# Cross-attention and a quantised feed-forward layer on one core: later queries transposed four batches at a time and spread by transfers inside SBUF

## The chip, the cores and the metric

The kernel runs on one core of a Trainium2 chip. The metric is the device time of one execution in microseconds. A core has a matrix engine (TensorE, PE in the profile), a vector engine (VectorE, DVE), an activation engine (ScalarE, ACT), GpSimd (POOL) and SyncE (SP), which here only starts transfers. Each engine executes its own instructions in order; engines wait for each other through semaphores.

## What is computed

For each of 32 batches of 128 tokens by 128 channels, in float32:

```python
x = x + xattn(ctx_2048, layernorm(x), b, itok)   # 16 heads of 8 channels
x = x + ffn(layernorm(x), w_gate, w_up, w_down)

# xattn: logits = Q K^T + b; keys at or past seq_len get -1e12; softmax over keys; weights V
# ffn:   bitlinear(silu(bitlinear(x, w_gate)) * bitlinear(x, w_up), w_down), inner width 512
# bitlinear: activations rounded to 8 bits per row, weights to -1, 0, 1
```

The context is 32 x 128 x 256: keys in the first 128 channels, values in the other 128.

## The kernel before, in words

The work on a batch is cut into some 35 stages, each one instruction or a short run of them on one engine. Each engine has a function `step(t)` that lists its stages in a fixed order written out by hand; `t.run(stage, -k)` in step s does the stage for batch s - k. So the engines run as a software pipeline over 32 batches, and a stage's offset says how many steps it lags. Steps of different engines carry the same number without being simultaneous: they are tied by the semaphores alone.

For one batch the stages are, in order of data:

- DVE `stats1_of`, `mean1_of` (L879, L885), for each second batch `neg_mean1` (L891); POOL `vare1_of`, `rstd1_of` (L364, L372), also for two batches at once.
- POOL `q_norm` (L384) normalises x and writes it into `q_apart`, a tile of four blocks. In block j only head j of each group of four heads stands, at its place; all else stays zero. PE `q_turn` (L667) transposes the four blocks into one PSUM bank, and ACT `q_out` (L524) copies the bank to `qT`: 128 channels by 4 x 128, zero-padded, so that one matmul per group of heads gives the scores of four heads.
- PE `k_turn` (L679), ACT `k_out` (L516).
- PE `score` (L690): four matmuls, one for each group of heads and bank, eight instructions in the trace. ACT `weigh` (L533): exp over 2048 columns. PE `sum_keys` (L713): 32 instructions, values beside a column of ones. ACT `sums_of` (L542), PE `sums_turn` (L728), DVE `denom_of`, `attn_of`, `x1_of` (L897, L902, L909): the attention result added to x.
- DVE `stats2_of`, `mean2_of` (L916, L925), POOL `xc_of`, `vare2_of`, `rstd2_of` (L414, L400, L408), DVE `x_peak_of`, `x_amp_of`, `x_inv_of`, `gate_scale`, `prod_scale`, `x_factor`, POOL `x_round` (L423): the second norm and the 8-bit rounding.
- PE `xq_turn` (L739), ACT `xqT_out` (L550), PE `project_gate` (L747), `project_up` (L759), ACT `tanh_of` (L559), DVE `silu_of` (L970), `h_product` (L980), `h_peak_of` (L986), `h_amp_of` (L992), `h_factor` (L998), `out_scale` (L1004), POOL `h_round` (L432).
- PE `hq_turn` (L772), ACT `hqT_out` (L567), PE `down` (L784, L785), DVE `finish` (L1012), SP `store` (L308).

Four PSUM banks hold the scores. The other four are shared: `outs` by the sums and the turned h, `turned` by the turned sums, the turned keys and the down product, `gates` by the turned x and the gate product, `ups` by the turned queries and the up product. The waits that keep two users of a bank apart are at the head of the PE stages.

At the start SP loads x and the context in five chunks (2, 2, 4, 8 and 16 batches), ACT the weights; the weights are summed, scaled and transposed between the first batches (`w_sum_of`, `w_scales`, `w_scale`, `w_turn`, `w_out`, `w_column_sums`). PE does 56 unread products first and 8 after each of the first two query transposes (L809). At the end `range_of` (L1017 to L1025) tests the softmax denominators; only if they are out of range a second, slower loop over all batches runs (`guarded`). With this data it does not run.

## Time and profile before

| what | value |
|---|---|
| median of 3 runs | 175.76 us (175.52 to 175.90) |
| the profiled execution | 175.24 us |
| its span, first to last instruction | 173.5 us |
| PE / DVE / ACT / POOL busy | 148.0 / 145.2 / 133.2 / 107.6 us |
| mean granted TensorE clock | 0.965 of full speed |
| score matmuls (L690), first and last start | 12.1 and 147.4 us |

The span is what the trace shows; 1.74 us of the execution lie outside it. Busy time counts an instant once however many instructions of the engine overlap in it, so the sum of an engine's durations can exceed its busy time. What an instruction costs a full engine is the distance from its start to the next one's start.

### The profile page before, as it was taken

The numbers are of one execution on the slowest core, as the hardware profiler recorded it, in microseconds if no ns is written. First come the engines' busy times: TensorE is split into PE (matmuls) and PEld (weight loads), VectorE is DVE, ScalarE is ACT, GpSimd is POOL, SyncE is SP. The second block draws the span as 40 slices with busy tenths as digits, with TensorE's granted clock in tenths as the row PEclk, the third lists the DMA queues.
The fourth block names the chain that finished last, engine by engine and source line by source line (L and its number), as shares of the span: only waits on it lengthen the run. The fifth ranks groups of instructions, "written<-read, shape, count | busy, mean of one in ns | idle before, by whom it ended". The sixth has DMA issues, their size and how long they took to land.

```text
span 173.5 us, 6183 instructions
## 1 busy us (share of the span) xinstructions
PE 148.0 (85%) x1949; PEld 92.1 (53%) x1979; DVE 145.2 (84%) x677; ACT 133.2 (77%) x235; POOL 107.6 (62%) x273
## 2 busy tenths in 40 slices
PE   1978897899999999999999999999999998864621
PEld 1954564455555555555555555555555554442310
DVE  2446755899999999999999998989898889899941
ACT  1178888888988888899999999888888888743300
POOL 6157556667676767676767676768686555446210
PEclk9999999999999999999999999999999999999655
DMA  1999991000000000000000000000000000000100
GB/s 31 281 322 335 308 335 35 6 0 17 19 15 19 17 19 17 19 17 21 15 19 15 21 15 21 15 21 15 21 15 19 15 15 21 15 21 17 30 15 21
DMA packets 12945, 9.60 MB, mean 55 GB/s; under 512 B 1008, under 2 KB 12272, under 8 KB 12912
## 3 DMA queue, kind: packets, MB, share of 16 engines
q1 hardware_dynamic: 11424, 8.39, 16.3%
q10 hardware_dynamic: 1488, 0.80, 1.6%
q8 instruction: 17, 0.28, 0.7%
q14 instruction: 16, 0.13, 0.3%
HBM read 7.09 MB, written 2.10 MB: 53 GB/s over the span
## 4 chain that ended last, share of the span: by engine, by line
PE 55%; issue 13%; DVE 7%; ACT 3%; POOL 1%; ACTq 0%; DVEq 0%; POOLq 0%
PE scores L690 17%; PE outs L713 12%; PE ups L667 7%; PE outs L772 5%; PE ups L759 4%; PE turned L728 3%; PE turned L679 3%; PE turned L784 3%; DVE h L980 2%; PE gates L739 1%; ACT qT L524 1%; DVE h_peak L986 1%; POOL hr L432 1%; PE turned L785 1%; DVE x_all L1012 1%
## 5 line engine op out<-in xcount | busy, mean ns | idle before, releaser
L533 ACT ACTIVATE probs<-scores,bias_all 128x2048 f32<-128x2048 f32 x32 | 63.1, 1970 | 14.5 <-PE scores L690 9.7
L690 PE MATMUL scores<-qT,kT 32*128 32x512 f32 x256 | 36.5, 639 | 4.2
L713 PE MATMUL outs<-probs,v_ones 128*32 128x128 f32 x1024 | 34.6, 276 | 0.0
L423 POOL TENSOR_SCALAR xr<-xc,x_fac 128x128 f32<-128x128 f32 x32 | 11.8, 368 | 28.0 <-issue 24.8
L713 PEld LDWEIGHTS outs<-probs,v_ones 128*32 128x32 f32 x1024 | 26.0, 109 | 4.9 <-issue 2.1
L432 POOL TENSOR_SCALAR hr<-h,h_fac 128x512 f32<-128x512 f32 x32 | 22.1, 690 | 5.4 <-issue 3.8
L980 DVE SCALAR_TENSOR_TENSOR h<-ups,prod_s,silu_g 128x512 f32<-128x512 f32 x32 | 23.5, 735 | 0.5 <-issue 0.5
L559 ACT ACTIVATE tanh_g<-gates,gate_s 128x512 f32<-128x512 f32 x32 | 22.0, 688 | 0.5 <-remote 0.3
L986 DVE TENSOR_REDUCE h_peak<-h 128x1 f32<-128x512 f32 x32 | 21.6, 676 | 0.1
L970 DVE SCALAR_TENSOR_TENSOR silu_g<-tanh_g,gates 128x512 f32<-128x512 f32 x32 | 21.5, 671 | 0.0
L667 PE MATMUL ups<-ident_f,q_apart 128*128 128x128 f32 x128 | 20.1, 279 | 1.6 <-POOL q_apart L384 0.9
L524 ACT ACTIVATE qT<-ups 128x512 f32<-128x512 f32 x32 | 19.6, 612 | 1.2 <-PE ups L667 1.2
L408 POOL TENSOR_TENSOR rstd<-vare,half_power 128x1 f32<-128x1 f32 x32 | 17.3, 541 | 2.5
L384 POOL TENSOR_SCALAR q_apart<-x_all,neg,rstd 128x128 f32<-128x128 f32 x32 | 14.5, 453 | 6.5 <-PE ups L667 5.4
L567 ACT ACTIVATE hqT<-outs 128x256 f32<-128x256 f32 x32 | 12.8, 401 | 7.1 <-PE outs L772 7.0
L414 POOL TENSOR_SCALAR xc<-x_all,mean 128x128 f32<-128x128 f32 x32 | 11.9, 373 | 9.5 <-DVE mean L925 9.5
L772 PE MATMUL outs<-ident_h,hr 128*128 128x128 f16 x128 | 12.7, 223 | 5.2 <-POOL hr L432 3.6
L667 PEld LDWEIGHTS ups<-ident_f,q_apart 128*128 128x128 f32 x128 | 13.7, 141 | 5.4 <-issue 2.8
L897 DVE RECIPROCAL denom_all<-turned 128x16 f32<-128x16 f32 x32 | 8.2, 258 | 8.8 <-PE turned L728 7.4
L690 PEld LDWEIGHTS scores<-qT,kT 32*128 32x128 f32 x256 | 10.0, 183 | 9.6 <-issue 9.2
L784 PE MATMUL turned<-w_downT,hqT 128*128 128x128 f16 x128 | 13.0, 227 | 2.4 <-DVE x_all L909 1.5
L759 PEld LDWEIGHTS ups<-w_upT,xqT 128*128 128x128 bf16 x32 | 3.1, 96 | 21.7 <-issue 21.2
(92 smaller groups left out, 297.8 us busy)
## 6 DMA issues: line engine op xcount, KB each, us to landing
ctx_all<-in_ctx SPq DMA_DIRECT2D x1, 2048.0 KB, 15.1
result<-x_all SPq DMA_DIRECT2D x32, 64.0 KB, 1.5
ctx_all<-in_ctx SPq DMA_DIRECT2D x1, 1024.0 KB, 11.9
ctx_all<-in_ctx SPq DMA_DIRECT2D x2, 256.0 KB, 7.0
ctx_all<-in_ctx SPq DMA_DIRECT2D x1, 512.0 KB, 9.6
x_all<-in_x SPq DMA_DIRECT2D x1, 512.0 KB, 9.5
x_all<-in_x SPq DMA_DIRECT2D x2, 128.0 KB, 5.8
w_raw<-in_w_gate ACTq DMA_DIRECT2D x1, 256.0 KB, 6.9
```

The lines of the kernel that those rows point to most:

```text
L432: pool.tensor_scalar(hr[:, p, :], h[:, p, :], h_fac[:, p, :], HALF_ROUND, ALU.mult, ALU.add).then_inc(hr_done, 1)
L524: act.activation(qT[:, p, :], q_ps[:, :], ACT.Copy).then_inc(qT_done, 1)
L533: act.activation(probs[:, p, :, :].rearrange("p h q -> p (h q)"), scores[:, :], ACT.Exp, bias=bias_all[:, t.at(k)], scale=SCALE).then_inc( ...
L559: act.activation(tanh_g[:, p, :], gates[:, :], ACT.Tanh, scale=gate_s[:, p, :]).then_inc(tanh_done, 1)
L667: last = pe.transpose(q_ps[:, 128 * j:128 * (j + 1)], q_apart[:, p, 128 * j:128 * (j + 1)], ident_f[:, :])
L690: last = pe.matmul(scores[:, 512 * g:512 * (g + 1)], kT[rows, p, :], qT[rows, p, :], start=True, stop=True)
L713: last = pe.matmul(sums_ps[32 * c:32 * (c + 1), 128 * r:128 * (r + 1)], pair[:, 32 * i:32 * (i + 1)], probs[:, p, 2 * (4 * r + c) + i, :], ...
L772: last = pe.transpose(turned_h[:, c * 128:(c + 1) * 128], low[:, c * 128:(c + 1) * 128], ident_h[:, :])
L784: pe.matmul(down_ps, hqT[:, p, c, :], w_downT[:, c, :], start=(c == 0), stop=False)
L970: dve.scalar_tensor_tensor(silu_g[:, p, :], tanh_g[:, p, :], 1.0, gates[:, :], ALU.add, ALU.mult).then_inc(silu_done, 1)
L980: dve.scalar_tensor_tensor(h[:, p, :], ups[:, :], prod_s[:, p, :], silu_g[:, p, :], ALU.mult, ALU.mult).then_inc(h_done, 1)
L986: dve.tensor_reduce(h_peak[:, p, :], h[:, p, :], AX.X, ALU.max, apply_absolute_value=True).then_inc(h_peaked, 1)
```

## The change

- Batches 0 to 7 keep the old way of the queries (`run_first`). `qT` grows from 2 to 8 batches, so after the first eight all its padding is zero for good.
- From batch 8 on POOL `q_later` writes a plain normalised row block `q_n`; PE `four_turn` transposes four batches in four instructions (one per batch, where there were four) into the bank `ups`; ACT `four_out` copies the bank to `q_rows`; and SP `place_four` starts 16 transfers from SBUF to SBUF, one for each head, of 8 partitions x 4 batches x 512 bytes, which put the heads at their padded places in `qT`. `score` of batch 4n waits for all 16. There are six such fours (n = 2 to 7).
- The order of the stages in every `step`, and their offsets, are written anew: the queries of batch s are turned around the time at which batch s - 8 is scored.
- Bank users move: the turned keys share `ups` with the up product and the fours; the turned h and the down product share `turned` (with the first eight queries); the sums and the turned sums share `outs`. With them the waits at the head of the PE stages change.
- `range_of` comes one step later on DVE, now with `h_factor` of the last batch ahead of it.
- The slower loop gets stages and semaphores of its own for the first norm.

```diff
+FIRST_BATCHES = 8
...
+    def run_first(self, stage, k):
+        if self.has(k) and self.value(k) < FIRST_BATCHES:
+            stage(self, k)
...
+    def run_four(self, stage, k):
+        if self.has(k) and self.value(k) >= FIRST_BATCHES and self.side(k, 4) == 3:
+            stage(self, self.value(k) // 4)
...
+        q_n = sb("q_n", [128, 8, D])
+        q_rows = sb("q_rows", [128, 2, 4 * 128])
+        qT = sb("qT", [128, 8, PLACES * 128])
...
+        q_ps = turned
+        hq_ps = turned[:, 0:256]
+        down_ps = turned[:, 256:384]
         sums_ps = outs[:, 0:256]
+        tokens_ps = outs[:, 256:512]
         xq_ps = gates[:, 0:128]
+        k_ps = ups[:, 0:128]
+        four_ps = ups
...
+            def place_four(t, n):
+                sp.wait_ge(rows_out, n - 1)
+                sp.wait_ge(scored, 4 * n - 4)
+                for head in range(HEADS):
+                    rows = slice(HD * head, HD * (head + 1))
+                    sides, j = slice(4 * (n % 2), 4 * (n % 2) + 4), head % PLACES
+                    sp.dma_start(qT[rows, sides, 128 * j:128 * (j + 1)],
+                                 q_rows[rows, n % 2, :].rearrange("p (b q) -> p b q", b=4)).then_inc(placed[n % 2], 16)
...
+            def q_later(t, k):
+                b = t.value(k)
+                pool.wait_ge(rstd1_set, t.count(k) - FIRST_BATCHES)
+                pool.wait_ge(neg1_set, t.count(k) - FIRST_BATCHES)
+                if b // 4 >= 4:
+                    pool.wait_ge(four_turned, b // 4 - 3)
+                pool.tensor_scalar(q_n[:, t.side(k, 8), :], row(x_all, t, k), neg1[:, b:b + 1], rstd1[:, b:b + 1],
+                                   ALU.add, ALU.mult).then_inc(q_set, 1)
...
+            def four_out(t, n):
+                act.wait_ge(four_turned, n - 1)
+                if n >= 4:
+                    act.wait_ge(placed[n % 2], DMAS_OF_FOUR * (n // 2 - 1))
+                act.activation(q_rows[:, n % 2, :], four_ps[:, :], ACT.Copy).then_inc(rows_out, 1)
...
+            def four_turn(t, n):
+                pe.wait_ge(kT_done, 4 * n - 3)
+                pe.wait_ge(q_set, 4 * n - 4)
+                for i in range(4):
+                    last = pe.transpose(four_ps[:, 128 * i:128 * (i + 1)], q_n[:, 4 * (n % 2) + i, :], ident_f[:, :])
+                last.then_inc(four_turned, 1)
...
             def sum_keys(t, k):
...
+                if t.has(k - 1):
+                    pe.wait_ge(x1_done, t.count(k - 1))
...
             def project_up(t, k):
...
+                if t.has(k + 11) and t.side(k, 4) == 0:
+                    pe.wait_ge(rows_out, t.value(k) // 4 + 1)
+                elif t.has(k + 4):
+                    pe.wait_ge(kT_done, t.count(k + 4))
...
             def hq_turn(t, k):
...
+                if t.has(k - 1):
+                    pe.wait_ge(finished, t.count(k - 1))
```

The new orders, with SP's, POOL's, ACT's, PE's and DVE's in turn (stages done once are left out but for `range_of`):

```python
SP:   store -16, place_four (fours) 0
POOL: h_round -16, x_round -14, vare2_of -13, rstd1_of (first) -5, xc_of -13, q_norm (first) -7, rstd2_of -13,
      vare1_of (first) -4, v_beside_ones -10, vare1_later_of 0, rstd1_later_of -1, q_later -2
ACT:  weigh -8, xqT_out -11, sums_of -9, k_out -7, q_out (first) -6, tanh_of -11, four_out (fours) 0, hqT_out -13
PE:   score -8, project_up -12, down -14, sum_keys -9, xq_turn -11, k_turn -7, q_turn (first) -6, hq_turn -13,
      project_gate -11, sums_turn -9, four_turn (fours) 0
DVE:  x_inv_of -17, silu_of -18, x_factor -17, stats2_of -16, h_product -18, mean2_of -16, finish -20, stats1_of 0,
      h_peak_of -18, gate_scale -17, mean1_of 0, x_peak_of -16, denom_of -15, h_amp_of -18, prod_scale -17,
      attn_of -15, out_scale -19, x_amp_of -16, h_factor -18, x1_of -15, range_of in step 49
```

The orders before (same form):

```python
PE:   sum_keys -3, k_turn -1, xq_turn -5, q_turn 0, hq_turn -7, sums_turn -3, project_gate -5, score -1,
      project_up -5, down -7
ACT:  q_out 0, hqT_out -7, tanh_of -5, weigh -1, sums_of -2, k_out 0, xqT_out -4
DVE:  prod_scale -17, x_factor -16, x1_of -15, h_factor -18, silu_of -17, stats2_of -15, finish -19, mean2_of -15,
      h_product -17, stats1_of 0, x_peak_of -15, h_peak_of -17, x_amp_of -15, out_scale -18, denom_of -14,
      h_amp_of -17, x_inv_of -15, gate_scale -15, mean1_of 0, attn_of -14, range_of in step 48
```

## Rows read from the trace of the kernel before

**Rows 1.** Page, busy tenths in 40 slices of the span: PE, DVE, granted clock.

```profile
PE   1978897899999999999999999999999998864621
...
DVE  2446755899999999999999998989898889899941
...
PEclk9999999999999999999999999999999999999655
```

**Rows 2.** Windows: PE, weight load, DVE, ACT, POOL busy; clock, DMA share, GB/s.

```profile
60.00:80.00 20.00, 19.41 (x277) 11.83 (x278) 19.40 (x93) 17.73 (x31) 14.59 (x37) 1.00 0.06 18
...
100.00:120.00 20.00, 19.36 (x276) 12.09 (x280) 18.29 (x79) 18.04 (x32) 15.15 (x38) 1.00 0.07 19
```

**Rows 3.** Page, the chain that ended last, by line.

```profile
PE scores L690 17%; PE outs L713 12%; PE ups L667 7%; PE outs L772 5%; PE ups L759 4%; PE turned L728 3%; PE turned L679 3%; PE turned L784 3%; DVE h L980 2%; PE gates L739 1%; ACT qT L524 1%; DVE h_peak L986 1%; POOL hr L432 1%; PE turned L785 1%; DVE x_all L1012 1%
```

**Rows 4.** Timeline of PE, one step: start us, duration us, instruction.

```profile
59.27 1.14 PE L690 MATMUL scores<-qT,kT 32*128 32x512 f32 x8
...
60.95 1.08 PE L713 MATMUL outs<-probs,v_ones 128*32 128x128 f32 x32
...
62.37 0.63 PE L667 MATMUL ups<-ident_f,q_apart 128*128 128x128 f32 x4
62.91 0.38 PE L772 MATMUL outs<-ident_h,hr 128*128 128x128 f16 x4
...
63.67 1.14 PE L690 MATMUL scores<-qT,kT 32*128 32x512 f32 x8
```

**Rows 5.** Timeline of ACT behind the first score of rows 4.

```profile
60.53 1.97 ACT L533 ACTIVATE probs<-scores,bias_all 128x2048 f32<-128x2048 f32 x1 [0.46 <-PE scores L690]
...
62.40 0.37 ACT L542 ACTIVATE sums_sb<-outs 128x256 f32<-128x256 f32 x1
...
62.66 0.28 ACT L516 ACTIVATE kT<-turned 128x128 f32<-128x128 f32 x1
...
62.82 0.29 ACT L550 ACTIVATE xqT<-gates 128x128 bf16<-128x128 f32 x1
...
63.04 0.60 ACT L524 ACTIVATE qT<-ups 128x512 f32<-128x512 f32 x1
```

**Rows 6.** Timeline of DVE, one step with the first norm's statistics in it.

```profile
60.30 0.68 DVE L970 SCALAR_TENSOR_TENSOR silu_g<-tanh_g,gates 128x512 f32<-128x512 f32 x1
...
63.56 0.26 DVE L897 RECIPROCAL denom_all<-turned 128x16 f32<-128x16 f32 x1 [0.15 <-PE turned L728]
...
64.61 0.67 DVE L970 SCALAR_TENSOR_TENSOR silu_g<-tanh_g,gates 128x512 f32<-128x512 f32 x1
```

**Rows 7.** Timeline of DVE: x1 of batches 3, 30 and 31.

```profile
33.34 0.28 DVE L909 TENSOR_TENSOR x_all<-x_all,turned 128x128 f32<-128x128 f32 x1
...
152.23 0.28 DVE L909 TENSOR_TENSOR x_all<-x_all,turned 128x128 f32<-128x128 f32 x1
...
156.06 0.28 DVE L909 TENSOR_TENSOR x_all<-x_all,turned 128x128 f32<-128x128 f32 x1
```

**Rows 8.** The stores (L308): issue ns min/median/max, and time to landing.

```profile
L308 SPq DMA_DIRECT2D result<-x_all x32: 340/340/358, 39.2 to 169.9; - x32
...
DMA to landing us min/median/max: 1.5/1.5/3.6
```

**Rows 9.** Timeline of the start: loads back to back, last weight sum.

```profile
0.81 0.45 SPq L302 DMA_DIRECT2D x_all<-in_x  x1
...
1.31 0.46 SPq L303 DMA_DIRECT2D ctx_all<-in_ctx  x1
...
11.74 0.62 ACT L479 ACTIVATE w_size<-w_raw 128x512 f32<-128x512 f32 x1
```

**Rows 10.** Timeline of the end.

```profile
166.62 0.16 DVE L998 RECIPROCAL h_fac<-h_amp 128x1 f32<-128x1 f32 x1
166.69 0.33 DVE L1012 SCALAR_TENSOR_TENSOR x_all<-turned,out_s,x_all 128x128 f32<-128x128 f32 x1
...
167.72 0.61 PE L772 MATMUL outs<-ident_h,hr 128*128 128x128 f16 x4 [2.71 <-POOL hr L432]
```

More of the change, by code:

```diff
@@ L308, in store @@
                 sp.dma_start(out[t.at(k)].rearrange("b s d -> s b d"), x_all[:, t.at(k), :]).then_inc(stored, 16)
+            def place_four(t, n):
[6 more added lines that the diff above has]
+                                 q_rows[rows, n % 2, :].rearrange("p (b q) -> p b q", b=4)).then_inc(placed[n % 2], 16)
             def step(t):
[L311 to L313 removed]
+                t.run(store, -16)
+                t.run_four(place_four, 0)
+            run(step, 16)
             sp.wait_ge(stored, 16 * B)
@@ L686, in score @@
                 pe.wait_ge(kT_done, t.count(k))
-                pe.wait_ge(qT_done, t.count(k))
+                if t.value(k) < FIRST_BATCHES:
+                    pe.wait_ge(qT_done, t.count(k))
+                else:
+                    pe.wait_ge(placed[n % 2], DMAS_OF_FOUR * (n // 2))
                 for g in range(GROUPS):
                     rows = slice(ROWS * g, ROWS * (g + 1))
-                    last = pe.matmul(scores[:, 512 * g:512 * (g + 1)], kT[rows, p, :], qT[rows, p, :], start=True, stop=True)
+                    last = pe.matmul(scores[:, 512 * g:512 * (g + 1)], kT[rows, p, :], qT[rows, t.side(k, 8), :], start=True, stop=True)
                 last.then_inc(scored, 1)
@@ L787, in step @@
             def step(t):
-                t.once(w_turn_gate, 4)
-                t.run(sum_keys, -3)
-                t.run(k_turn, -1)
-                t.run(xq_turn, -5)
-                t.once(w_total_of, 2)
-                t.run(q_turn, 0)
-                t.once(between_first, 0)
-                t.once(between_first, 1)
-                t.run(hq_turn, -7)
-                t.once(w_column_sums, 4)
-                t.once(w_turn_down, 3)
-                t.run(sums_turn, -3)
-                t.run(project_gate, -5)
-                t.once(w_turn_up, 2)
-                t.run(score, -1)
-                t.run(project_up, -5)
-                t.run(down, -7)
+                t.run(score, -8)
+                t.run(project_up, -12)
+                t.run(down, -14)
+                t.once(w_turn_gate, 10)
+                t.run(sum_keys, -9)
+                t.run(xq_turn, -11)
+                t.run(k_turn, -7)
+                t.run_first(q_turn, -6)
+                t.once(between_first, 6)
+                t.once(between_first, 7)
+                t.run(hq_turn, -13)
+                t.run(project_gate, -11)
+                t.once(w_turn_down, 8)
+                t.once(w_total_of, 7)
+                t.run(sums_turn, -9)
+                t.once(w_turn_up, 8)
+                t.once(w_column_sums, 8)
+                t.run_four(four_turn, 0)
             def unread_products(n):
@@ L815, in _ @@
             unread_products(56)
-            run(step, 7)
+            run(step, 14)
             range_turn()
```

230 lines of the change are left out of this document (115 added, 115 removed).

## The prediction

> **What bounds the kernel now.** I read the busy slices first, then the windows, the chain, and last one step of each engine in the timeline. The slices show PE and DVE both at nine tenths or more from about 35 to 145 us, and the clock at full speed until the last 13 us [rows 1]. So totals cannot say which of the two is the bound. The windows sharpen it: PE is busy 19.4 of 20 us early and late, while DVE falls from 19.4 to 18.3 [rows 2], because the statistics of the first norm run 15 batches ahead of x1 and are over at half time. The pace does not change with DVE's load: x1 of batch 3 starts at 33.34 and that of batch 31 at 156.06, 122.7 us for 28 steps, 4.40 us each but for the last, 3.83 us, where PE has run out of queries and scores [rows 7]. The chain runs through PE's lines, the query transposes (L667) at 7% among them [rows 3]. PE sets the pace, with DVE close behind.
>
> **Queries off PE.** In a step of 63.67 - 59.27 = 4.40 us the four query transposes hold PE from 62.37 to 62.91, 0.54 us [rows 4]; in the steps in which they start sooner behind the xq transpose it is a little more, and I take 0.60. The 0.63 us of all four, not four times the duration of one, is what they cost. For 24 batches they go, and for each four of them one such group of four returns. PE alone could then go at 4.40 - 0.60 = 3.80 a step, plus 0.60/4 = 0.15 for the fours: 3.95.
>
> **ACT's copies.** A query copy takes 0.60 us [rows 5]; 24 go and 6 return, 11 us of ACT, which is not the bound. But score and exp form a round: from the start of the score to that of the exp 60.53 - 59.27 = 1.26 (0.12 of it the handover behind the score's end), to the next copy 1.87, xqT before the sums now 62.82 - 62.66 = 0.16, from the sums to the key copy 0.26, the copy 0.28 and a handover of 0.1, together 3.93 [rows 4, 5]. four_turn waits for that key copy, so it lies on this round with its 0.60: three steps of 3.93 and one of 4.53, 4.08 on average. four_out (0.60) stands behind tanh and ahead of hqT; project_up waits for it, but score comes first with 1.14 us, so I cost it at nothing; were that cover gone, it would cost 0.60 x 6 = 3.6 us.
>
> **DVE.** Nothing is removed. A step with the early statistics takes 64.61 - 60.30 = 4.31 us, 0.15 of it a wait [rows 6]: 4.16 of work. Without them it is 156.06 - 152.23 = 3.83 [rows 7]. The new order puts at least one instruction between dependent ones, as the old did, so I change neither figure.
>
> **New waits on PE.** sum_keys waits for x1 of the batch before, as the turned sums now lie in its bank; behind it stand xq, k, hq, gate and sums, and ACT waits for those. In the old step sum_keys follows the score at 60.95 - 59.27 = 1.68 us [rows 4]. The turned sums now come right ahead of a score, so x1, whose chain starts with a denom and ends 64.61 - 63.56 = 1.05 us later at the latest [rows 6], is done with 0.6 us to spare. hq_turn waits for finish of the batch before. That closes a round over DVE and PE: from denom to the end of finish about 3.0 us, an estimate: DVE's 3.83 [rows 7] less h_peak, x_peak and the small ones behind finish; then hq, the turned sums and the gate, 63.67 - 62.91 = 0.76 [rows 4], and two handovers of 0.12. Together 4.0 us. It is no longer than the others, but it has nothing to spare.
>
> **The pace, then.** Up to x1 of batch 16, with the statistics, DVE's 4.16 is the longest, and I take 4.20. After it the rounds of 4.08 and 4.0 meet DVE's 3.83, and I take 4.10. The 28 steps from batch 3 to 31 take 13 x 4.20 + 15 x 4.10 = 116.1 us in place of 122.7: 6.6 us less. The bounds are PE's 3.95 and DVE's 4.16 below (13 x 0.04 + 15 x 0.10, about 2 us better) and, above, 4.30 throughout, where each new wait costs 0.1 to 0.2.
>
> **POOL.** A query writes 0.45 us now; the plain form is like xr, a little less. POOL has 5 us of each 20 free [rows 2] and its queries run eight batches ahead. Nothing, if DVE keeps its lead; at the start it is in the next term.
>
> **SP and the transfers.** SP passes 16 more issues per four between two stores. A store of 64 KB takes SP 0.34 us and lands after 1.5 us [rows 8]; two loads are issued 0.50 us apart at the start, the second long before the first lands [rows 9]. So 16 issues take 16 x 0.34 = 5.4 to 16 x 0.50 = 8.0 us, and the last lands 1.5 us later. They begin some 1.1 us after score 4n - 4 starts (four_out must be done) and must be there at score 4n, four steps or 16.4 us later. 1.1 + 8.0 + 1.5 = 10.6 leaves 5.8 us. I cost them at nothing. The stores behind them wait up to 8 us, which matters to nobody, as the last four is placed long before the end. No row shows a transfer inside SBUF: its landing I bound by nothing and by 3.6 us, the slowest store [rows 8]; both leave room.
>
> The Trainium skill (DMA: Bandwidth & Descriptors, section Anatomy of one DMA) puts a fixed cost of about 2.0 us on each DMA of the GpSimd path; paid in full and in series it would be 32 us for 16, twice the room, an estimate by that page. What it would do here is the second rival.
>
> **Start.** ACT now sums the third weight (it starts at 11.74 and takes 0.62 us [rows 9]) ahead of key copy 0; the weights are scaled, turned and written in one PE step behind score 0, and POOL does all three scalings ahead of the values of batch 0. Followed with the old durations, score 0 comes 0.6 us late, x1 of batch 0 about 1 us, and since the old start has waits of its own that shrink, x1 of batch 3 comes 0.5 us late. The ends are 0 and +2.0. I take +0.5.
>
> **End.** In the old order h_factor of the last batch stands behind range_of: h_factor starts at 166.62 and hq at 167.72 [rows 10]. The new order frees it, but hq must now wait for finish of batch 30, which stays behind range_of at 166.69, 0.33 us long [rows 10]. hq can start at about 167.1: 0.6 us sooner. The ends are 0 and -1.0.
>
> **Sum.** +0.5 - 6.6 - 0.6 = -6.7 us against the profiled execution: span 173.5 to 166.8, and with the 1.7 us around it 168.5. The median of before lies 0.5 us above the profiled execution, so 169.0 against the median. I say 168.7, between the two.
>
> **Rivals.**
> - *The step stays near 4.30.* Several rounds of 3.9 to 4.2 us meet, and each late handover is passed on. For it: the old chain changes over to ACT's query copy now and then, although PE is nearly full [rows 3]. Against it: the new order leaves 0.6 us at x1. 28 x 4.30 = 120.4, 2.3 less, with the start and the end 172.8.
> - *The transfers come late.* If 16 transfers ran one after the other at a landing of 1.5 us each [rows 8], they would take 24 + 1.1 us against 16.4, 8.7 us late in each of six fours: 168.7 + 52 = 221. It decides from (16.4 - 1.1 - 1.5)/16 = 0.86 us per transfer. Against it: the loads overlap [rows 9].
> - *The shared banks set the pace* (slower). finish comes after h_product and the turned h behind finish, the gate behind the turned h, tanh and the sums behind the gate, and DVE's next denom behind those. The round is 4.0 us by my count. From 4.40 on nothing is left; at 4.50 it is 28 x 4.50 = 126.0, 3.3 more, or 178.4. For it: the old kernel kept finish off this path, and hq waited there for a copy only.
> - *The clock falls at the start*, where the weights' chain now leaves PE waits in one step: the end shows the cost, four transposes at 0.61 against 0.38 us [rows 4, 10]. A stretch of 4 to 8 us at half clock costs some 3 us: 171.7. Against it: the old start has waits too and keeps its clock [rows 1].
> - *DVE alone is the bound* and nothing is won: its 4.16 against 4.40 speaks against it, and 175.2 would need a DVE step longer than the trace has.
>
> **Numbers.** The forecast has 0.62, the step at 4.30 0.20, the clock 0.04, the banks 0.08, late transfers 0.03, no change 0.03. A measurement can tell about 0.2%, 0.35 us. So faster 0.86, within 0.2% 0.03, slower 0.11. The forecast's own range is 166.3 (pace 2 us better) to 171 (start +2.0); to hold 8 in 10 it reaches past the 172.8 of the first rival to 174.
>
> **What will show it.** Right: starts of L690's successors 4.2 us apart before the last statistics and 4.1 after; PE no longer at 97% in 100 to 120; DVE at 97% or more up to half time; a score step of 4.5 in each four; sixteen issues of under 0.5 us, landed 4 us or more before their score. Wrong: PE idle before the scores of batch 8, 12 and so on with a DMA as releaser; idle time before sum_keys or hq_turn with DVE as releaser and a step of over 4.3; a granted clock under 1.00 before 150 us; x1 of batch 3 after 35.5 us.

## The result and the profile after

The median fell from 175.64 us (175.49 to 175.90) to 173.38 us (172.53 to 173.71, four executions), a ratio of 0.986 with a 95% interval of 0.982 to 0.990. Forecast were 168.7 us and a range of 166 to 174. So the direction held and the time lies inside the range, but the gain is 2.3 us and not 6.7. The profiled execution took 173.15 us; its span is 171.2 against 173.5.

The page after, busy tenths of PE and DVE, granted clock and DMA, in 40 slices, to be laid beside [rows 1]:

```profile
PE   1947899979999999999999999999999999856641
...
DVE  2436656887999999999999989998999999998751
...
PEclk9999999999999999999999999999999999995555
DMA  1899992011001120112011201120113000000010
```

PE is as full as before, the clock now falls in the last four slices instead of the last three, and the DMA row shows the fours as ones and twos. The windows after (columns as in [rows 2]):

```profile
60.00:80.00 20.00, 19.67 (x275) 11.33 (x274) 19.80 (x102) 17.30 (x28) 14.96 (x38) 1.00 0.19 45
100.00:120.00 20.00, 19.55 (x275) 11.45 (x273) 18.21 (x86) 17.85 (x31) 13.25 (x35) 1.00 0.15 32
152.00:154.00 2.00, 0.58 (x6) 0.28 (x5) 2.00 (x13) 0.69 (x2) 0.82 (x2) 1.00 0.04 11
154.00:156.00 2.00, 1.39 (x7) 0.71 (x7) 2.00 (x10) 0.28 (x1) 1.31 (x4) 0.60 0.10 28
156.00:158.00 2.00, 1.20 (x7) 0.45 (x5) 1.52 (x7) 0.96 (x2) 0.97 (x2) 0.50 0.02 4
```

PE is still "busy" for 98% of the window from 60 to 80 us, although query transposes of 0.54 us a step are gone. That share will turn out to say nothing about what bounds the step. For the account of the time, x1 of batches 3 and 31, from DVE's timeline, against [rows 7]:

```profile
34.90 0.27 DVE L992 TENSOR_TENSOR x_all<-x_all,outs 128x128 f32<-128x128 f32 x1
...
152.72 0.27 DVE L992 TENSOR_TENSOR x_all<-x_all,outs 128x128 f32<-128x128 f32 x1
```

| stretch | before | after | difference | forecast |
|---|---|---|---|---|
| to x1 of batch 3 | 33.34 | 34.90 | +1.6 | +0.5 |
| its 28 steps to batch 31 | 122.7 | 117.8 | -4.9 | -6.6 |
| behind x1 of batch 31 | 17.4 | 18.5 | +1.0 | -0.6 |
| span | 173.5 | 171.2 | -2.3 | -6.7 |

Of the 4.4 us that are missing, 1.7 lie in the steps, 1.1 in the start and 1.6 in the end.

**The steps.** A step without a four takes 4.09 us and one with a four 4.53, early and late alike. 28 x 4.09 = 114.5; five fours lie in this stretch (the first one is ahead of x1 of batch 3) and add 5 x 0.44 = 2.2; one stall adds 1.1: 117.8. One step of PE and ACT, from the timeline of the kernel after:

```profile
119.28 1.14 PE L777 MATMUL scores<-qT,kT 32*128 32x512 f32 x8
...
120.54 1.97 ACT L614 ACTIVATE probs<-scores,bias_all 128x2048 f32<-128x2048 f32 x1 [0.51 <-issue]
...
122.41 0.27 ACT L631 ACTIVATE xqT<-gates 128x128 bf16<-128x128 f32 x1
...
122.49 0.38 PE L851 MATMUL turned<-ident_h,hr 128*128 128x128 f16 x4
122.56 0.39 ACT L623 ACTIVATE sums_sb<-outs 128x256 f32<-128x256 f32 x1
...
123.00 0.20 PEld L805 LDWEIGHTS outs<-ident_f,sums_sb 128*128 128x128 f32 x2 [0.18 <-ACT sums_sb L623]
...
123.37 0.31 PEld L777 LDWEIGHTS scores<-qT,kT 32*128 32x128 f32 x8 [0.17 <-issue]
```

From score to exp 1.26, to the xqT copy 1.87, to the sums copy 0.15, to the turned sums 0.44, to the next score 0.37: 4.09. This round, through exp and the sums copy, closes exactly. PE waits in it for ACT (0.18 us before L805), and the turned sums stand ahead of the score, which needs nothing from them. I call it the sums' round. DVE does not set the step: it is 4.09 both where DVE is busy 19.80 of 20 us and where it is busy 18.21.

**The stall** is in the step that holds the first hq turn. PE's and ACT's timeline:

```profile
36.97 0.60 PE L745 MATMUL turned<-ident_f,q_apart 128*128 128x128 f32 x4
...
37.79 0.62 ACT L598 ACTIVATE qT<-turned 128x512 f32<-128x512 f32 x1
38.55 0.38 PE L851 MATMUL turned<-ident_h,hr 128*128 128x128 f16 x4 [0.98 <-ACT qT L598]
...
39.30 1.14 PE L777 MATMUL scores<-qT,kT 32*128 32x512 f32 x8
```

The first hq turn has to wait until the query copy of batch 7 has left the bank `turned`; the gate and the sums stand behind it on PE. The wait is that for `qT_done` of all first batches at the head of `hq_turn`. The step from score 34.08 to score 39.30 is 5.22 us long.

**The end.** PE's, ACT's and DVE's timeline, against [rows 10]:

```profile
159.08 0.63 PE L824 MATMUL gates<-w_gateT,xqT 128*128 128x512 bf16 x1
...
160.46 0.69 DVE L1053 SCALAR_TENSOR_TENSOR silu_g<-tanh_g,gates 128x512 f32<-128x512 f32 x1 [0.86 <-ACT tanh_g L640]
...
162.34 0.59 PE L851 MATMUL turned<-ident_h,hr 128*128 128x128 f16 x4 [0.87 <-DVE x_all L1095]
...
165.46 0.58 PE L851 MATMUL turned<-ident_h,hr 128*128 128x128 f16 x4 [1.34 <-DVE x_all L1095]
...
167.28 0.35 DVE L1095 SCALAR_TENSOR_TENSOR x_all<-turned,out_s,x_all 128x128 f32<-128x128 f32 x1 [1.90 <-PE turned L860]
```

The clock is at 0.60 in the window 154 to 156 and at 0.50 (1.2 of 2.4 GHz) from then on. Before, it held 1.00 up to 160 us and was 0.84 in the window 160 to 162. In both kernels PE had done little just ahead of the fall: it was busy 0.58 of 2 us in 152 to 154 after, and 0.67 in this window before:

```profile
158.00:160.00 2.00, 0.67 (x6) 0.43 (x6) 2.00 (x12) 0.91 (x2) 0.94 (x4) 1.00 0.13 37
```

The gate matmul takes 0.63 us instead of 0.38, and hq waits for finish. The last finish starts 2.3 us earlier than before (169.55), where x1 of batch 31 had been 3.3 us earlier.

**The transfers.** The DMA row of the tile `qT`, and one four on SP's queue:

```profile
L352 SPq DMA_DIRECT2D qT<-q_rows x96: 685/686/1410, 30.9 to 126.9; - x96
```

```profile
65.55 11.63 SPq L352 DMA_DIRECT2D qT<-q_rows  x16
```

An issue takes SP 0.69 us, twice a store's 0.34 [rows 8], and sixteen take 11.6. Their score starts at 81.58, over four us after the last issue at 77.2, and no wait for a DMA stands before it.

### The profile page after: what moved, and what is told of

It reads as the page before. It is cut to its first block, busy times and chain, and to the rows that moved or that the text cites. A ratio compares the mean times of both kernels' runs of the same rounds, so it can differ in the third digit from the quotient of the medians.

```text
span 171.2 us, 6045 instructions
## 1 busy us (share of the span) xinstructions
PE 148.0 (86%) x1907; PEld 88.2 (51%) x1907; DVE 142.5 (83%) x677; ACT 125.9 (74%) x217; POOL 107.6 (63%) x273
## 4 chain that ended last, share of the span: by engine, by line
PE 64%; issue 13%; DVE 8%; ACT 6%; DMA 4%; POOL 2%; SPq 1%; DVEq 0%; ACTq 0%; POOLq 0%
PE scores L777 18%; PE outs L794 13%; PE turned L851 6%; PE outs L805 6%; PE gates L824 5%; DMA x_all<-in_x 4%; PE ups L838 4%; PE gates L816 3%; PE turned L859 3%; ACT probs L614 3%; PE ups L763 2%; PE ups L753 2%; DVE stats L955 1%; ACT xqT L631 1%; DVE x_all L1095 1%
## 5 line engine op out<-in xcount | busy, mean ns | idle before, releaser
L851 PE MATMUL turned<-ident_h,hr 128*128 128x128 f16 x128 | 13.1, 228 | 5.8 <-DVE x_all L1095 3.1
L980 DVE RECIPROCAL denom_all<-outs 128x16 f32<-128x16 f32 x32 | 8.2, 256 | 9.5 <-PE outs L805 8.8
L648 ACT ACTIVATE hqT<-turned 128x256 f32<-128x256 f32 x32 | 12.1, 378 | 5.0 <-PE turned L851 5.0
L467 POOL TENSOR_TENSOR vare<-mean,eps_col 128x1 f32<-128x1 f32 x32 | 6.1, 191 | 15.0 <-DVE mean L1008 15.0
L859 PEld LDWEIGHTS turned<-w_downT,hqT 128*128 128x128 f16 x128 | 9.8, 102 | 9.5 <-ACT hqT L648 6.5
L851 PEld LDWEIGHTS turned<-ident_h,hr 128*128 128x128 f16 x128 | 8.2, 100 | 11.0 <-issue 10.6
L805 PE MATMUL outs<-ident_f,sums_sb 128*128 128x128 f32 x64 | 13.6, 294 | 0.1
L824 PE MATMUL gates<-w_gateT,xqT 128*128 128x512 bf16 x32 | 12.8, 401 | 0.8 <-ACT xqT L631 0.4
L838 PE MATMUL ups<-w_upT,xqT 128*128 128x512 bf16 x32 | 12.9, 404 | 0.0
## 6 DMA issues: line engine op xcount, KB each, us to landing
ctx_all<-in_ctx SPq DMA_DIRECT2D x1, 1024.0 KB, 12.1
```

The source lines that it names most:

```text
L805: last = pe.transpose(tokens_ps[:, 128 * r:128 * (r + 1)], sums_sb[:, p, r, :], ident_f[:, :])
L838: pe.matmul(ups[:, :], xqT[:, p, :], w_upT[:, :], start=True, stop=True).then_inc(upped, 1)
L851: last = pe.transpose(turned_h[:, c * 128:(c + 1) * 128], low[:, c * 128:(c + 1) * 128], ident_h[:, :])
L859: pe.matmul(down_ps, hqT[:, p, c, :], w_downT[:, c, :], start=(c == 0), stop=False)
```

## The experiments

Theory A, after the result: the sums' round sets the step in the kernel after. Theory B, that of the prediction: PE's own work does. All "steps" are distances between starts of exp or score in the profile. Kernels of one group ran beside the kernel before on one chip.

### Is PE the bound? Half of the down products left out, after and before

```diff
-                for c in range(NC):
+                for c in range(NC // 2):
                     pe.matmul(down_ps, hqT[:, p, c, :], w_downT[:, c, :], start=(c == 0), stop=False)
```

> The changed kernel with two of the four products of down left out (half of the down product is missing), about 0.2 us of PE less in each step. Theory A, the round over ACT sets the pace (score start to exp 1.26, exp to xqT 1.87, to the sums copy 0.15, the copy 0.39, handover 0.05, turned sums 0.37 until the next score = 4.09): the score to score distance stays at 4.09 within 0.03 in steps without a four and 4.53 with one. Theory B, PE is full and sets the pace, as forecast and as it was before: 4.09 falls by 0.15 to 0.2, some 5 us over the kernel. Theory C, DVE sets it: unchanged too, but then e3 is unchanged as well.

> The kernel before with the same two products left out (half of the down product is missing). If PE sets the pace there, the step of 4.40 falls by 0.15 to 0.2 us and the kernel by some 5 us. If the exp round or DVE sets it, the step stays at 4.40.

After: 172.24 us, one execution, 0.3 us under the lowest of the kernel after; steps of 4.09 and 4.53 as before the cut. From x1 of batch 3 to that of batch 31 it takes 117.8 us, as the kernel after does; what it gained lies mostly ahead of that (x1 of batch 3 at 34.35 against 34.90), where the load of the key bias let DVE go on 0.7 us sooner. Before: 175.36 against 175.52, steps of 4.40. The total of PE's work sets the step in neither kernel, full as its row looks. B fell in both.

### Is it exp's round? Exp over 14 of 16 heads

```diff
-                act.activation(probs[:, p, :, :]..., scores[:, :], ACT.Exp,
+                act.activation(probs[:, p, 0:14, :]..., scores[:, 0:14 * 128], ACT.Exp,
```

> The changed kernel with the exp over 14 of 16 heads (the last two heads are left out, their weights are 1). The exp falls from 1.97 to about 1.73 us. Theory A, round over ACT: the step falls from 4.09 by up to 0.24, until PE's own 3.95 or DVE's 4.16 (while the statistics run) or 3.83 stops it: 4.0 to 4.1 early, 3.9 late, 3 to 4 us over the kernel. Theory B, PE full: no change. Theory C, DVE: no change.

170.54 us, exp 1.97 to 1.76. The steps became 4.02 late, and 4.02 to 4.20 while the early statistics run. So 0.07 of the 0.21 came through in the late steps: A holds, and the next round stands at 4.02. Before the first hq turn and down products the steps had fallen by 0.21, from 3.92 to 3.71 and from 4.09 to 3.87. The trace of a late step shows which round is next:

```profile
117.53 1.14 PE L778 MATMUL scores<-qT,kT 32*128 32x512 f32 x8
...
120.21 0.33 PE L818 MATMUL gates<-ident_f,xr 128*128 128x128 f32 x1
...
120.58 0.28 ACT L632 ACTIVATE xqT<-gates 128x128 bf16<-128x128 f32 x1
...
121.18 0.44 PE L807 MATMUL outs<-ident_f,sums_sb 128*128 128x128 f32 x2
...
121.55 1.14 PE L778 MATMUL scores<-qT,kT 32*128 32x512 f32 x8
```

The xqT copy starts 0.04 us behind the end of the xq turn (120.54) and no longer behind the exp. The way from score to score is 2.68 through PE's own queue (score, up and down products, sums over keys), 0.37 to the xqT copy, 0.60 over the sums copy to the turned sums and 0.37 to the next score: 4.02. It is not the prediction's round over finish and hq. No run cuts this round by itself. In the early steps DVE is busy 19.93 of 20 us (60 to 80), so there it may be DVE that stops the fall; that is not tested.

### Do the transfers cost anything? All 96 left out

The waits on them go too (`score` waits for `rows_out`, `four_out` for nothing in their place).

```diff
-                    sp.dma_start(qT[rows, sides, ...], q_rows[rows, ...]).then_inc(placed[n % 2], 16)
```

> The changed kernel without the 96 transfers inside SBUF (scores of batches 8 to 31 are taken with the queries of the first eight); the fours are still transposed and copied. If the transfers are hidden: within 0.3 us of the changed kernel. If their traffic or SP's late stores cost something: 1 us or more faster.

172.92 us (172.38 to 173.02), ratio 0.985 (0.983 to 0.987), against 0.986 (0.982 to 0.990) with them: no difference that this tells. Steps unchanged at 4.09 and 4.53. The transfers are hidden.

### The stall: the first hq turn at the end of its step

```diff
-                t.run(hq_turn, -13)
+                if t.step != 13:
+                    t.run(hq_turn, -13)
...
                 t.run(sums_turn, -9)
+                if t.step == 13:
+                    t.run(hq_turn, -13)
```

> The changed kernel with hq_turn of batch 0 moved to the end of its PE step, behind the gate and the turned sums. In the changed kernel PE stood 0.98 us before it, waiting for the copy of the queries of batch 7, which lie in its bank. If that stop was on the path: 0.7 to 1.0 us faster than the changed kernel, and the score step 5.2 us long at 34 to 39 us falls to about 4.4. If it was covered: no change.

172.52 us (172.22 to 173.96), ratio 0.982 (0.980 to 0.984). The step went from 5.22 to 4.79: 0.43 of the 1.13 us. hq still waited 0.31 us for the query copy. The median fell by 0.86 us, so the step explains half of it, and the forecast of a step of 4.4 missed.

### The tail: unread products in PE's steps 41 to 44

```diff
+            def keep_warm(t, n):
+                if 41 <= t.step <= 44:
+                    pe.wait_ge(weighed, B)
+                    unread_products(n)
...
                 t.run(down, -14)
+                keep_warm(t, 16)
```

> The changed kernel with 16 unread products in each of PE's last four feed-forward steps (from batch 27 down on), in time in which PE stands. If the half clock from 154 us on costs what the tail lost (the lead at h of batch 29 was 3.7 us over the kernel before, at h of batch 31 2.0): the clock stays at 1.00 until 163 us or later and the kernel is 1.2 to 1.8 us faster. If the tail is bound by DVE alone: no change, or up to 1 us slower.

171.89 us (171.48 to 173.11), ratio 0.981 (0.977 to 0.986). The windows of this kernel in the tail:

```profile
156.00:158.00 2.00, 1.55 (x24) 1.40 (x25) 1.97 (x5) 0.45 (x2) 1.06 (x2) 1.00 0.00 0
158.00:160.00 2.00, 1.16 (x13) 0.69 (x13) 1.50 (x7) 1.06 (x3) 0.69 (x1) 1.00 0.14 41
```

The clock stays at 1.00, and the last finish starts at 165.65 instead of 167.28. Of these 1.6 us some 0.35 were there before the tail (x1 of batch 31 at 152.36 against 152.72). From x1 of batch 31 to the last finish it is 13.29 us against 14.56, so the half clock in the tail cost 1.3 us.

### The sums copy ahead of the xqT copy

```diff
 ACT:
-                t.run(xqT_out, -11)
                 t.once(w_out_down, 8)
                 t.run(sums_of, -9)
+                t.run(xqT_out, -11)
 PE:
-                t.run(project_gate, -11)
...
                 t.run(sums_turn, -9)
+                t.run(project_gate, -11)
```

> The changed kernel with sums_of ahead of xqT_out on ACT and sums_turn ahead of project_gate on PE; no work is added or left out. Theory A (round over exp, ACT's copies and PE's last transposes): 1.26 + 1.87 + 0.26 + 0.27 + 0.05 + 0.31 = 4.02 in place of 4.09, and the denominators start sooner, so that the round over finish and hq_turn shortens too; while the first norm's statistics run DVE stops it at 4.1 to 4.2. In all 1 to 2 us faster than the changed kernel. If PE's own work or the turned h (finish) set the pace: no change.

173.56 us (173.42 to 175.1), ratio 0.989 (0.987 to 0.991): no gain. The step became 4.14:

```profile
124.78 0.38 ACT L623 ACTIVATE sums_sb<-outs 128x256 f32<-128x256 f32 x1
...
125.21 0.44 PE L805 MATMUL outs<-ident_f,sums_sb 128*128 128x128 f32 x2 [0.18 <-ACT sums_sb L623]
125.49 0.38 PE L824 MATMUL gates<-w_gateT,xqT 128*128 128x512 bf16 x1
125.80 0.71 PE L777 MATMUL scores<-qT,kT 32*128 32x512 f32 x4
```

The 0.15 us won ahead of the copy are lost behind it: the gate now stands on the round too, with 0.31 us. My expectation had left out that it queues behind the turned sums.

### All three together

> The three edits of e5, e6 and e7 together. If they act on separate parts (start, tail, steady steps) their gains add: 3 to 4.5 us faster than the changed kernel, 169 to 170.5 us.

172.18 us (172.05 to 173.51), ratio 0.981 (0.979 to 0.983): the longer step ate what the other two gave. The profile fell into an execution with a slow start. Its PE row:

```profile
19.41 1.80 PE L794 MATMUL outs<-probs,v_ones 128*32 128x128 f32 x32 [0.65 <-POOL v_ones L460]
```

The first sum over keys takes 1.80 us instead of 1.08, the granted clock from 20 to 22 us is 0.50, and score 2 starts at 22.83 against 21.55. The profiles of the two runs before it that moved hq or the sums show the same. PE had stood 1.16 us (for the down weights) and 0.65 us (for the values) just before. But the kernel after stands 1.16 and 0.66 us in the same places and keeps its clock at 1.00, so these gaps alone do not tell when the clock falls. Executions of these kernels fall into two groups some 1.3 us apart (172.2 to 172.6 and 173.9 for the late hq turn).

### What bound the kernel before? Half of the query transposes, and half of their copy, left out there

```diff
-                for j in range(PLACES):
+                for j in range(PLACES if t.step + k < 2 else 2):
                     last = pe.transpose(q_ps[...], q_apart[...], ident_f[:, :])
```

> The kernel before, with two of the four query transposes of each batch from the third on and with half of the query copy (blocks 2 and 3 of qT keep the queries of the first two batches, so the scores of later batches are computed with stale rows there; nothing else is left out). The PE work taken away is about 0.27 us a step, no more than the down products taken away in the earlier run, which moved no step. Theory of the bank round (denom, h_product, query transposes, hq, sums_turn, denom): these transposes lie in that round and the down products don't, so the step falls by about the transposes' time, from 4.40 to 4.13 or to whatever round stands next (between 4.09 and 4.20), and the kernel from 175.5 to about 168 to 170. Theory of the prediction (PE's total sets the pace): both cuts are worth the same, and as the other moved nothing, so would this one. A third outcome, 4.40 kept, would leave the pace of before unexplained.

175.0 us and 4.40 a step: the third outcome. One early step fell from 4.61 to 4.40, all others stayed. Not even the query transposes set the step on their own. PE and ACT show why:

```profile
108.60 1.97 ACT L534 ACTIVATE probs<-scores,bias_all 128x2048 f32<-128x2048 f32 x1 [0.46 <-PE scores L691]
...
110.47 0.37 ACT L543 ACTIVATE sums_sb<-outs 128x256 f32<-128x256 f32 x1
...
110.98 0.38 PE L773 MATMUL outs<-ident_h,hr 128*128 128x128 f16 x4 [0.23 <-ACT sums_sb L543]
...
111.20 0.39 PE L729 MATMUL turned<-ident_f,sums_sb 128*128 128x128 f32 x2
...
111.74 0.71 PE L691 MATMUL scores<-qT,kT 32*128 32x512 f32 x4
```

The turned h now waits openly for the sums copy, because in the kernel before both use the bank `outs`. The sums' round of before is thus score to exp 1.26, exp to sums copy 1.87, to hq 0.51, to the next score 0.76: 4.40. The same distances can be read in [rows 4, 5]: 59.27, 60.53, 62.40, 62.91, 63.67. There the query transposes end in the moment in which the sums copy ends, so the wait did not show.

### The same with exp over 14 heads: alone, with half down, with half the transposes

The diffs are those above, put together.

> The kernel before, exp over 14 of the 16 heads (the weights of heads 14 and 15 are left at one), 0.21 us shorter in each step. Three rounds of 4.40 us can be read in the trace of before: PE's own work without an idle gap; the round of the sums (score to exp 1.26, exp to sums copy 1.87, copy to the turned h, which shares its bank, 0.52, turned h 0.22, turned sums 0.23, gate 0.30); and the round of the bank ups (h_product, query transposes, turned h, turned sums, denom). If the round of the sums alone bound the kernel, the step falls to 4.19 and the kernel by 5.5 us; if one of the others is as long, it stays at 4.40 and 175 us.

> The kernel before with both cuts: half of the down products and exp over 14 heads. Each alone leaves or is expected to leave the step at 4.40. Theory of two rounds (PE's own work and the round of the sums, equally long): together they give about 4.19 a step and 170 us. Theory with the ups round (the down products and the exp aren't in it): 4.40 and 175 us still.

> The kernel before with half of the query transposes and of their copy, and exp over 14 heads. It shortens all three readings: PE by 0.22, the round of the sums by 0.21, the ups round by 0.22. Both theories say 4.18 to 4.20 a step, about 170 us. If it stays over 4.3, a round that I have not read sets the pace of before.

| kernel before, with | us (one execution) | late steps |
|---|---|---|
| exp cut | 171.35 | 4.23 |
| exp and down products cut | 170.71 | 4.23 |
| exp and query transposes cut | 168.71 | 4.18 |
| query transposes cut | 175.0 | 4.40 |

Beside them the kernel before had 175.2 (175.6 for the last row). With exp cut the late step falls by 0.17 of 0.21, so the sums' round bound it, alone. The early steps, with the first norm's statistics on DVE, fall less, to 4.26 to 4.36. The next thing stands at 4.23. It is not PE's total, since the down products change nothing, but it goes away with the query transposes:

```profile
111.51 0.73 DVE L984 SCALAR_TENSOR_TENSOR h<-ups,prod_s,silu_g 128x512 f32<-128x512 f32 x1
...
112.28 0.38 ACT L543 ACTIVATE sums_sb<-outs 128x256 f32<-128x256 f32 x1
112.38 0.63 PE L668 MATMUL ups<-ident_f,q_apart 128*128 128x128 f32 x4
...
112.85 0.39 PE L775 MATMUL outs<-ident_h,hr 128*128 128x128 f16 x4
...
113.50 0.26 DVE L901 RECIPROCAL denom_all<-turned 128x16 f32<-128x16 f32 x1 [0.26 <-PE turned L731]
```

Here, with exp cut, hq starts 0.57 us behind the start of the sums copy, not 0.51: it waits for the end of the transposes. And these wait for the bank `ups`, which h_product reads until 112.24. This round closes: from h_product to the transposes 0.87, over hq and the turned sums to the denom 1.12, and on DVE to the next h_product, at 115.74, 2.24: 4.23. In my expectations I had put PE and the round over `ups` at 4.40 each. `ups` is 4.23 and PE's total 4.23 or less.

### A better version: late first hq turn, warm tail, products at the start

```diff
                 t.once(w_turn_down, 8)
+                t.once(fill_gates, 8)
...
+            def fill_gates():
+                pe.wait_ge(w_meaned, 1)
+                for _ in range(16):
+                    pe.matmul(gates[:, 0:128], ones_h[:, :], ident_h[:, :], start=True, stop=True)
...
                     pe.wait_ge(w_columns_ready, 1)
+                    for _ in range(8):
+                        pe.matmul(outs[:, 0:128], ones_h[:, :], ident_h[:, :], start=True, stop=True)
```

> The changed kernel with the first hq turn at the end of its PE step (it took 0.43 us out of that step) and with unread products in PE steps 41 to 44 (they were worth about 1.5 us), without the earlier sums copy, which made each step 0.05 us longer. If the two are independent: 173.4 - 0.4 - 1.5 = 171.5 us median, about 0.7 under the kernel that had all three. If the tail's products hide what the start costs, or if the three-part kernel's result came from the other pieces, it stays at 172.2.

> The same, and sixteen unread products on PE before the turn of the up weights in its step 8 and eight before the first sum over keys, where PE stood for 1.16 and 0.66 us. Theory of the two starts (in some executions the granted clock falls to half from about 20 us because PE stood twice before it, which costs 1.3 us): the low start is not seen any more, and the executions lie within 0.5 us of each other, at 171.0 to 171.5. Rival (the fall at the start has another cause): the executions still lie in two groups about 1.3 us apart, as without the products. A small cost is possible, 0.1 to 0.3 us, if the products push the turn of the up weights into the wait for the down weights.

> The changed kernel with the start's products alone: 16 before the turn of the up weights, 8 before the first sum over keys. Theory of the two starts: score 2 starts at 21.6 us in the profile and never at 22.9, the executions agree within 0.6 us, and the median is at 172.6 to 173.0, the lower of what the changed kernel showed. Rival (the products don't bear on the spread): executions from 172.5 to 173.7 as before, the median at 173.4.

| the changed kernel with | us (all executions) | ratio to before |
|---|---|---|
| nothing | 173.38 (172.53 to 173.71) | 0.986 (0.982 to 0.990) |
| late hq, warm tail | 171.25 (171.14 to 171.27) | 0.975 (0.974 to 0.977) |
| late hq, warm tail, start | 170.49 (170.44 to 170.58) | 0.971 (0.970 to 0.972) |
| start alone | 172.36 (172.11 to 172.40) | 0.981 (0.980 to 0.983) |

The start's products look like 0.8 us, but the profiles say otherwise. The first query transpose of the second and the third row:

```profile
10.38 0.66 PE L745 MATMUL turned<-ident_f,q_apart 128*128 128x128 f32 x4 [2.01 <-POOL q_apart L451]
```

```profile
9.60 0.66 PE L745 MATMUL turned<-ident_f,q_apart 128*128 128x128 f32 x4
```

They differ by 0.78 us, ahead of any of the added products. In every profile DVE's first statistics, and with them the first queries, stand behind its work on the key bias (`masked_bias`), which waits for the load of that bias. It starts at 6.33 to 6.48 us in some profiles and at 6.84 to 7.24 in the others; in these two kernels it is 7.15 and 6.37, in the kernel after 7.12. That is the whole step from 171.25 to 170.49, and most of that from 173.38 to 172.36. Whether the products keep the slow start away stays open: they ran nine times without one, but the kernel of the second row did too, five times.

### What are the fours worth? Without them, and with a query transpose for each batch put back

The first kernel leaves the queries of batches 8 to 31 out entirely. The second adds to it, for each of these batches, the old work on PE and ACT in the new order, four transposes of 128 columns into `ups` and one copy of 512 columns:

```diff
+                t.run_later(q_each_turn, -7)
                 t.run(k_turn, -7)
...
                 t.run(k_out, -7)
+                t.run_later(q_each_out, -7)
```

> The kernel with the late first hq turn and the unread products at the start and in the tail (170.5 us), without the fours: no transpose, copy or transfer of the queries from batch 8 on, whose scores are computed with the queries of the first eight. Theory: each four costs its transposes' distance on the round of the sums, 0.44 us, and its copy and transfers nothing: 6 x 0.44 = 2.6 us, steps of 4.09 throughout, 167.9 us. If steps fall under 4.09, the copy (0.6 us on ACT) or the transfers slowed other steps too; if the time falls by much less than 2.6, the fours' steps took up slack of others.

> The kernel of the last run (new banks and orders, no fours), with the old way's work on PE and ACT put back for each batch from 8 on: four transposes of 128 columns into the bank ups ahead of the key's, and one copy of 512 columns behind the key copy, for which the up product waits (their result is not used; the scores still take the queries of the first eight batches). It asks what the fours themselves are worth beside the new banks and orders. Theory that PE would then be the bound: of a step of 4.09 PE stood 0.18 us, so 3.91 + 0.54 = 4.45 a step, 24 batches at +0.36 over 4.09, about 177.5 us, and the fours would be worth 7 us against it. Theory that most of the step's gain came with the turned h's new bank: PE's own work in before was no more than 4.23 us with all four transposes (the step of the run with the short exp), so 4.23 or less here, 24 x 0.14 = 3.4 us over 168.9 or less, 172.3 or less, and the fours would be worth under 2 us.

Both have the late hq turn, the warm tail and the start's products.

| queries from batch 8 on | us (all executions) | steps |
|---|---|---|
| in fours | 170.49 (170.44 to 170.58) | 4.09, each fourth 4.53 |
| none | 168.94 (168.91 to 168.99) | 4.09, half of the early ones 4.16 |
| each batch, the old way | 170.68 (170.58 to 170.70) | 4.22 and 4.29 early, 4.15 late |

The kernel without queries has the late landing (its score 0 starts at 13.36, that of the fours at 12.60), so the fours cost 1.55 + 0.8 = 2.3 us, near the 6 x 0.44 = 2.6 expected. Its early steps alternate between 4.09 and 4.16, and DVE is busy all of the 20 us from 60 to 80: without the fours, DVE is about as long as the sums' round while the statistics run. The kernel with the old way has the early landing like that of the fours (score 0 at 12.50), so these two can be compared as they stand: the old way in the new order costs hardly more. Its PE and ACT:

```profile
110.76 1.97 ACT L615 ACTIVATE probs<-scores,bias_all 128x2048 f32<-128x2048 f32 x1 [0.19 <-issue]
...
112.35 0.60 PE L761 MATMUL ups<-ident_f,q_apart 128*128 128x128 f32 x4
...
113.34 0.38 PE L812 MATMUL outs<-ident_f,sums_sb 128*128 128x128 f32 x2
...
114.91 1.97 ACT L615 ACTIVATE probs<-scores,bias_all 128x2048 f32<-128x2048 f32 x1 [0.19 <-issue]
```

The transposes lie in the time in which ACT does its exp; only some 0.06 us a step come out of them late, and 0.13 to 0.20 early. I had read PE's free time off one idle gap (0.18 us) and expected 4.45 from it; the rows of a full looking PE hide more than that. So of the change's gain per step nearly all is due to the banks and orders, and 0.2 us of the whole, 0.1%, to the fours. Two things are not shown. The banks and the orders were not taken apart. And the old way is put back only on PE and ACT: POOL still writes the plain rows, and no score waits for the query copy, so the whole old way may cost more and the 0.2 us is what this run can show, not a bound.

## Why the prediction was right and wrong

- **PE sets the pace, and the query transposes' 0.60 of 4.40 is the gain: wrong, and the step that failed in the mechanism.** The step of before is the sums' round; cutting PE work alone, even these transposes, left it at 4.40, and cutting exp gave 4.23. The pace that did not change with DVE's load excluded DVE, not ACT's round. I had laid that round out for the new kernel but never closed it for the old one, where [rows 4, 5] hold it. The fourth rival even says that hq waited there for a copy: that was the wait on the round. Of the time it cost little, as the pace in the sum came from the rounds over ACT and DVE. The terms that made the gain too small are the end (1.6 us), the start (1.1 us) and, within the steps, the stall (1.1 us).
- **The round over ACT, 3.93: the mechanism right, closed over the wrong copy.** It went over the key copy. The turned sums stand ahead of the score on PE and wait for the sums copy, and through them it is 4.09. What the change won per step, 4.40 to 4.09, came from this round: hq (0.22) and gate (0.31) no longer stand behind the sums copy, since hq left its bank and the turned sums come last: from the start of the copy to the next score 0.51 + 0.76 = 1.27 before, 0.44 + 0.37 = 0.81 now, and the xqT copy ahead of it costs 0.15.
- **The fours, +0.60 each: right in place, 0.44 in size.** They lie on the round. That the queries of single batches would be dear beside them was wrong: put back, they cost the same.
- **DVE, 4.16 with the early statistics: a few hundredths too long.** Without the fours the early steps average 4.12. The 13 early steps, up to x1 of batch 16, took 55.7 us where 54.6 were forecast, and the stall is the difference. That the average was met was in part luck: 4.20 is what the sums' round gives, three steps of 4.09 and one of 4.53, and not DVE's 4.16 with a margin. The 15 late steps took 62.1 for 61.5.
- **hq's wait for finish (4.0): costs nothing in the steps,** and is not the next bound either: the 4.02 with a shorter exp closes over the xq turn. The wait of the first hq turn for the query copy stands in the kernel after and not in the sum: 1.1 us.
- **sum_keys' wait for x1: right,** no row shows it.
- **The transfers at nothing: right in effect, wrong in the price.** 0.69 us an issue where I took 0.34 to 0.50; the room of 16.4 us held. The Trainium skill (DMA: Bandwidth & Descriptors, section Anatomy of one DMA) puts about 2.0 us of fixed cost on each DMA of the GpSimd path; in series that would be 32 us for a four, an estimate by that page. These transfers are started by SP, and the trace doesn't show them in series: the last is issued 11.6 us after the first, and four us later the score runs without a wait.
- **Start, +0.5: measured +1.6.** 1.3 us of it stand at score 0 (12.1 to 13.41): 0.65 is the later landing of the key bias (`masked_bias` at 6.47 before, 7.12 after; first query transpose at 9.70 and 10.35), which belongs to no step of the change that I can name. The other 0.6 has the forecast size, but two thirds of it have another cause than the weights: the second query transposes start 1.86 us behind the first where it was 1.43, and PE stands there 0.64 us for POOL, whose new order puts the next pair's `rstd1_of` ahead of the second `q_norm`. The first four adds 0.44, less what the next steps win.
- **End, -0.6: measured +1.0.** The freed h_factor was outdone by the clock. My clock rival put the fall at the start; in the profile it came at the end, some 6 us earlier than before, with the work only 3.3 us earlier, and cost 1.3 us. PE had stood 1.11 us at 154.3, ahead of the xq turn; before, it first stood as long (1.44 us) at 160.4. That each fall follows such a stand is what the two traces show. The unread products kept the clock up, but which gap matters was not tested. Even at full clock the end is short of the forecast: with the unread products the stretch behind x1 of batch 31 takes 17.2 us, 0.2 less than before (whose own tail runs in part at half clock) and not 0.6, and hq waits there for finish. At the start the clock did fall in the profiles of three variants.
- **Late transfers, shared banks at 4.50, DVE alone: did not occur.** Of the signs, a score step of 4.5 in each four and DVE at 97% or more early held (4.53 and 99%); PE below 97% from 100 to 120 us and issues of under 0.5 us did not (98% and 0.69).

## What to carry to other kernels

A PE row at 98% is no proof that PE binds. Close each round in one step of the timeline, start to start, through the copies and the banks that two stages share: the one whose distances sum to the step is the bound, and it must be done for the old kernel before anything is called a gain. Before building a cheaper way for some work, leave half of it out: here one run with half of it left out kept the step at 4.40.

A stage that shares a bank with another is on the other's round. The new banks and order together were worth 0.1 to 0.25 us in each step, and the fours 0.2 us in all beside the old way's work on PE and ACT. And when a change empties PE in the tail, put unread products there and look at the granted clock.

## What the runs showed of the hardware

- SP took 0.686 us to issue a transfer inside SBUF of 8 partitions x 4 x 512 bytes, and 0.340 for a store of 64 KB from 128 partitions.
- The half clock showed up in two places: in the tail of each profile without products, behind PE's first long stand there (1.11 us after, 1.44 before), and in three profiles from 20 us on, behind gaps of 1.16 and 0.65 us. The same gaps in the kernel after left the clock at 1.00, so they are not enough to bring it about. It made the first sum over keys 1.80 us instead of 1.08.
- The load of the key bias lets DVE go on at 6.33 to 6.48 us in one group of profiles and at 6.84 to 7.24 in another. The kernel before and its variants had the early one in all profiles; of the kernel after and its variants nine had the late one and four the early one. Whether a kernel keeps to one is not shown, and the cause is open.
